# A graph network's last stage run on pairs of row blocks, and its first edge layer summed into two tables instead of four

## What was changed

The number of tables of the first edge layer goes from four to two; so do the clears, the loads of the tensor-product stage, and the additions there. The last stage works on pairs of blocks, with four sets of buffers (two pairs) moved to another tile. Gathers of a pair wait for the transposes of the pair that used their buffers, and for VectorE's first read of it. TensorE multiplies a pair and then transposes the next one; ScalarE evicts the next pair before it takes the root of this one; loads of `basetab` and stores are issued by SyncE.

```diff
-ACC0 = 4
+ACC0 = 2
...
-        gain = sb("gain", [P, 2, 4])
-        fidx = sb("fidx", [P, 2], i32)
+        gain = sb("gain", [P, 2, 4, 2])
+        fidx = sb("fidx", [P, 4], i32)
...
-        lasts = room(zz, 400, 2 * DM).rearrange("p (r d) -> p r d", r=2)
-        base = room(zz, 1300, 2 * MAPS).rearrange("p (r d) -> p r d", r=2)
-        result = room(zz, 2724, 2 * D).rearrange("p (r d) -> p r d", r=2)
-        lastT = room(zz, 1700, 2 * 4 * P).rearrange("p (r d) -> p r d", r=2)
+        lasts = room(arena, 0, 4 * DM).rearrange("p (r d) -> p r d", r=4)
+        base = room(arena, 1800, 4 * MAPS).rearrange("p (r d) -> p r d", r=4)
+        result = room(arena, 2500, 4 * D).rearrange("p (r d) -> p r d", r=4)
+        lastT = room(arena, 3200, 4 * 4 * P).rearrange("p (r d) -> p r d", r=4)
...
+        def pairs_of_blocks(eng, body):
+
+            looped(eng, (NB // 2 - 1) // 2, lambda i: (body(2 * i, i, 0), body(2 * i + 1, i, 1)))
+            body(NB // 2 - 1, (NB // 2 - 1) // 2, 0)
...
             looped(sp, EB - 1, totals_out)
             totals_out(EB - 1, True)
             store_total(SLOTS - 1, 3)
-            for s in range(2):
-                sp.wait_ge(f_st[s], 16 * (NB // 2))
+            sp.wait_ge(e_acc, SLOTS + 1)
+
+            def load_base(h, s):
+                sp.dma_start(base[:, 2 * s:2 * s + 2, :],
+                             basetab[bass.ds(2 * P * h, 2 * P), :].rearrange("(b p) d -> p b d", p=P)).then_inc(f_base[s], 16)
+
+            def store_blocks(h, i, s):
+                sp.wait_ge(f_out, h + 1)
+                sp.dma_start(out[bass.ds(2 * P * h, 2 * P), :].rearrange("(b p) d -> p b d", p=P),
+                             result[:, 2 * s:2 * s + 2, :]).then_inc(f_st[s], 16)
+
+            def store_and_load(h, i, s):
+                store_blocks(h, i, s)
+                load_base(h + 2, s)
+
+            load_base(0, 0)
+            load_base(1, 1)
+            PB = NB // 2
+            looped(sp, (PB - 3) // 2, lambda i: (store_and_load(2 * i, i, 0), store_and_load(2 * i + 1, i, 1)))
+            store_and_load(PB - 3, None, 0)
+            store_blocks(PB - 2, None, 1)
+            sp.wait_ge(f_out, PB)
+            sp.dma_start(out[N - TAILB - P:N - TAILB, :], result[:, 0, :]).then_inc(f_st[0], 16)
+            sp.dma_start(out[N - TAILB:N, :], result[0:TAILB, 1, :]).then_inc(f_st[0], 16)
+            sp.wait_ge(f_st[0], 16 * (PB // 2 + 2))
+            sp.wait_ge(f_st[1], 16 * (PB // 2))
...
-            def last_totals(h):
-                for s in range(2):
-                    n = 2 * h + s
-                    wait(pool, f_out, n - 1)
-                    nc.gpsimd.tensor_copy(fidx[:, s:s + 1], lastrow[:, bass.ds(n, 1)]).then_inc(f_idx, 1)
-                    pool.wait_ge(f_idx, n + 1)
+            def last_totals(h, i, s):
+                wait(pool, f_T, h - 1)
+                wait(pool, f_v, 7 * (h - 2) + 1)
+                nc.gpsimd.tensor_copy(fidx[:, 2 * s:2 * s + 2], lastrow[:, bass.ds(2 * h, 2)]).then_inc(f_idx, 1)
+                pool.wait_ge(f_idx, h + 1)
+                for b in range(2):
+                    r = 2 * s + b
                     plain(pool)
-                    pool.indirect_dma_start(lasts[:, s, :], None, acctab,
-                                            bass.IndirectOffsetOnAxis(ap=fidx[:, s:s + 1].bitcast(u32), axis=0)
+                    pool.indirect_dma_start(lasts[:, r, :], None, acctab,
+                                            bass.IndirectOffsetOnAxis(ap=fidx[:, r:r + 1].bitcast(u32), axis=0)
                                             ).then_inc(f_row[s], 16)
 
-            looped(pool, NB // 2, last_totals)
+            pairs_of_blocks(pool, last_totals)
...
-                nc.vector.tensor_tensor(pair[0:NP, :], agg[0:NP, b, 0:2 * D], agg[0:NP, b, 2 * D:4 * D],
-                                        ALU.add).then_inc(c_pair, 1)
-                dve.wait_ge(c_pair, n + 1)
-                nc.vector.tensor_tensor(ac[0:NP, b, :], pair[0:NP, 0:D], pair[0:NP, D:2 * D], ALU.add).then_inc(c_prep, 1)
+                nc.vector.tensor_tensor(ac[0:NP, b, :], agg[0:NP, b, 0:D], agg[0:NP, b, D:2 * D], ALU.add).then_inc(c_prep, 1)
...
-            def finish(h):
-                for s in range(2):
-                    n = 2 * h + s
-                    m, g = bank[4 + s], gain[:, s, :]
-                    dve.wait_ge(f_row[s], 16 * (h + 1))
-                    nc.vector.tensor_scalar(g[:, 0:1], lasts[:, s, DM - 1:DM], 1.0, None, ALU.max).then_inc(f_v, 1)
-                    dve.wait_ge(f_v, 7 * n + 1)
-                    nc.vector.reciprocal(g[:, 1:2], g[:, 0:1]).then_inc(f_v, 1)
-                    dve.wait_ge(f_v, 7 * n + 2)
-                    dve.wait_ge(f_base[s], 16 * (h + 1))
-                    nc.vector.tensor_tensor(g[:, 2:3], g[:, 1:2], base[:, s, D:MAPS], ALU.mult).then_inc(f_v, 1)
-                    dve.wait_ge(f_v, 7 * n + 3)
-                    dve.wait_ge(f_mm, n + 1)
-                    nc.vector.tensor_scalar(g[:, 3:4], m[:, 0:1], g[:, 2:3], g[:, 2:3], ALU.mult, ALU.mult).then_inc(f_v, 1)
-                    dve.wait_ge(f_v, 7 * n + 4)
-                    wait(dve, f_out, n - 1)
...
-                    nc.vector.reciprocal(rstd[:, s:s + 1], sd[:, s:s + 1]).then_inc(f_v, 1)
-                    dve.wait_ge(f_v, 7 * n + 7)
-                    wait(dve, f_st[s], 16 * h)
-                    o = result[:, s, :]
-                    nc.vector.tensor_scalar(o[:, 0:S0], y[:, s, 0:S0], mv[:, s, 0:1], rstd[:, s:s + 1], ALU.subtract, ALU.mult)
-                    nc.vector.tensor_scalar(o[:, S0:D].rearrange("p (u k) -> p k u", k=3),
-                                            y[:, s, S0:D].rearrange("p (k u) -> p k u", k=3), mv[:, s, 0:1],
-                                            rstd[:, s:s + 1], ALU.subtract, ALU.mult).then_inc(f_out, 1)
-
-            looped(dve, NB // 2, finish)
+            def finish(h, i, s):
+                of = slice(2 * s, 2 * s + 2)
+                g = gain[:, s, :, :]
+                maps = [bank[4 + s][:, MAPS * b:MAPS * (b + 1)] for b in range(2)]
+                dve.wait_ge(f_row[s], 32 * (i + 1))
+                nc.vector.tensor_scalar(g[:, 0, :], lasts[:, of, DM - 1], 1.0, None, ALU.max).then_inc(f_v, 1)
+                dve.wait_ge(f_v, 7 * h + 1)
+                nc.vector.reciprocal(g[:, 1, :], g[:, 0, :]).then_inc(f_v, 1)
+                dve.wait_ge(f_v, 7 * h + 2)
+                dve.wait_ge(f_base[s], 16 * (i + 1))
+                nc.vector.tensor_tensor(g[:, 2, :], g[:, 1, :], base[:, of, D], ALU.mult).then_inc(f_v, 1)
+                dve.wait_ge(f_v, 7 * h + 3)
+                dve.wait_ge(f_mm, h + 1)
+                for b in range(2):
+                    last = nc.vector.tensor_scalar(g[:, 3, b:b + 1], maps[b][:, 0:1], g[:, 2, b:b + 1], g[:, 2, b:b + 1],
+                                                   ALU.mult, ALU.mult)
+                last.then_inc(f_v, 1)
+                dve.wait_ge(f_v, 7 * h + 4)
+                wait(dve, f_out, h)
+                for b in range(2):
+                    last = nc.vector.scalar_tensor_tensor(out=y[:, b, :], in0=maps[b][:, 1:MAPS], scalar=g[:, 3, b:b + 1],
+                                                          in1=base[:, 2 * s + b, 0:D], op0=ALU.mult, op1=ALU.add)
+                last.then_inc(f_v, 1)
+                dve.wait_ge(f_v, 7 * h + 5)
+                for b in range(2):
+                    last = nc.vector.bn_stats(st6[:, b, :], y[:, b, :])
...
+                last.then_inc(f_var, 1)
+                dve.wait_ge(f_sd, h + 1)
+                nc.vector.reciprocal(rstd[:, :], sd[:, :]).then_inc(f_v, 1)
+                dve.wait_ge(f_v, 7 * h + 7)
+                wait(dve, f_st[s], 16 * i)
+                for b in range(2):
+                    o = result[:, 2 * s + b, :]
+                    nc.vector.tensor_scalar(o[:, 0:S0], y[:, b, 0:S0], mv[:, b, 0:1], rstd[:, b:b + 1], ALU.subtract, ALU.mult)
+                    last = nc.vector.tensor_scalar(o[:, S0:D].rearrange("p (u k) -> p k u", k=3),
+                                                   y[:, b, S0:D].rearrange("p (k u) -> p k u", k=3), mv[:, b, 0:1],
+                                                   rstd[:, b:b + 1], ALU.subtract, ALU.mult)
+                last.then_inc(f_out, 1)
+
+            pairs_of_blocks(dve, finish)
...
-            def output_maps(h):
-                for s in range(2):
-                    n = 2 * h + s
-                    pe.wait_ge(f_row[s], 16 * (h + 1))
-                    wait(pe, f_Ts, n - 1)
+            def transpose_f(h, i, s):
+                pe.wait_ge(f_row[s], 32 * (i + 1))
+                wait(pe, f_Ts, h - 1)
+                for r in range(2 * s, 2 * s + 2):
                     for c in range(4):
                         w = P if c < 3 else S0
-                        last = nc.tensor.transpose(bank[s][0:w, P * c:P * (c + 1)], lasts[:, s, P * c:P * c + w], ident[:, :])
```

(77 more changed lines are left out.)

## What the kernel has to compute

```python
def _L0_gnn_ref(node_features, edge_index, edge_attr_tensor, ...):   # first edge layer
    row, col = edge_index[0], edge_index[1]                          # src, dst
    e0, e1 = edge_attr_tensor[:, 3:4], edge_attr_tensor[:, None, :3]
    xj0, xj1 = _split(node_features[col])
    m0, m1 = _tp(xj0, xj1, e0, e1, wm000, wm011, wm101, wm110)
    d0, d1 = _lin(xj0, xj1, lm0, lm1)
    agg = jax.ops.segment_sum(_merge(m0 + d0, m1 + d1), row, num_segments=N)
    a0, a1 = _split(agg)
    x0, x1 = _split(node_features)
    u0, u1 = _tp(x0, x1, a0, a1, wu000, wu011, wu101, wu110)         # tensor product by node
    ud0, ud1 = _lin(x0, x1, lu0, lu1)
    return node_features + _merge(u0 + ud0, u1 + ud1)

def _L1_gnn_ref(x, node_attr, edge_scalars, edge_attr_sh, edge_src, edge_dst, ...):
    h = silu(edge_scalars @ (Wfc1 / 4))
    w0, w1, w2, w3 = split(h @ (Wfc2 / 8))
    f0, f1 = x0 @ Wl1_0 * a / 8, einsum('num,uv->nvm', x1, Wl1_1) * a / sqrt(32)
    ...                                      # mid0..mid3: products of w, f[edge_src] and sh
    n0, n1, n2, n3 = smean(mid0), smean(mid1), smean(mid2), smean(mid3)   # means by edge_dst
    scal, vec = concat(n0, n1), concat(n2, n3)
    alpha = scal @ Wa * a / sqrt(96)
    conv = concat(scal @ Wl2_s * a / sqrt(96), einsum('num,uv->nvm', vec, Wl2_v) * a / sqrt(96))
    return sc + alpha * conv

x = _layernorm(x + _L0_gnn_ref(x, stack([src, dst]), edge_attr_4, ...))
x = _layernorm(x + _L1_gnn_ref(x, node_vec1, edge_attr_16, edge_attr_4, src, dst, ...))
```

## The kernel as it stood

| | |
|---|---|
| time, median of 3 runs | 12,299.91 us (12,248.68 to 12,341.3) |
| profiled execution: time, span | 12,237.25 us, 12,234.7 us |
| busy share of the span | TensorE 84%, VectorE 72%, GpSimd 67%, ScalarE 35% |
| stretch 0 to 300 us (node maps) | TensorE busy 189.98, VectorE 17.26; granted clock 1.00; 169 GB/s |
| stretch 800 to 5,500 (first edge layer) | TensorE 3,874.61, GpSimd 3,819.90; granted clock 0.60 |
| stretch 5,700 to 7,900 (tensor product) | TensorE 1,978.30, VectorE 1,759.40; granted clock 0.64 |
| stretch 8,100 to 11,300 (second edge layer) | TensorE 3,031.56, VectorE 2,941.68; granted clock 0.91 |
| stretch 11,600 to 12,235 (last stage) | TensorE 322.68, VectorE 195.11, ScalarE 79.13; granted clock 0.52 |
| VectorE's waits for x in the node maps | 376.7 us before 50 copies |

### One profiled run, no edit

The page is one execution under the profiler, slowest core; times in us unless marked ns, Lnnn a source line. Parts: engine busy times, 40 slices in busy tenths (PEclk is TensorE's granted clock), DMA queues, the critical chain, the costliest instruction groups (busy, mean ns, idle before and its releaser), DMA issues. The chain is left out here.

```text
span 12234.7 us, 206103 instructions
## 1 busy us (share of the span) xinstructions
PE 10266.2 (84%) x46345; PEld 7814.7 (64%) x46345; DVE 8788.8 (72%) x27986; ACT 4336.5 (35%) x15405; POOL 8161.5 (67%) x7207
## 2 busy tenths in 40 slices
PE   6588888888888888888799999988889999999655
PEld 2277777777777777777678777777644444444333
DVE  0666666666666666666688888899769999999433
ACT  2100000000000000000266666677447777777311
POOL 0078888888888888888776566677447777777211
PEclk9965556666655655665676666677679999999655
DMA  5455555555555555555411111111257878888611
GB/s 169 146 110 111 111 111 112 111 112 111 111 111 111 110 110 110 110 111 110 90 30 29 28 28 29 29 32 32 53 154 216 217 217 215 216 217 200 93 53 51
DMA packets 985743, 1353.96 MB, mean 111 GB/s; under 512 B 278722, under 2 KB 803720, under 8 KB 985582
## 3 DMA queue, kind: packets, MB, share of 16 engines
q0 software_dynamic: 535008, 964.86, 39.7%
q1 hardware_dynamic: 402489, 357.41, 9.1%
q10 hardware_dynamic: 48212, 31.31, 0.9%
HBM read 865.67 MB, written 487.33 MB: 111 GB/s over the span
## 5 line engine op out<-in xcount | busy, mean ns | idle before, releaser
L1026 PE MATMUL weight<-shared 128*128 128x64 f32 (+2 forms) x16640 | 3744.8, 402 | 943.4 <-issue 700.4
L1026 PEld LDWEIGHTS weight<-shared 128*128 128x128 f32 x16640 | 3438.7, 297 | 1216.9 <-issue 1061.3
L474 POOL DMA_INDIRECT acc<-shared,sidx x1664 | 2757.7, 1657 | 518.8 <-issue 462.4
L522 POOL DMA_INDIRECT rectab<-shared x1666 | 1795.3, 1078 | 905.0 <-issue 861.0
L1261 ACT ACTIVATE shared<-weight 128x160 f32<-128x160 f32 x1664 | 506.1, 304 | 5091.5 <-PE weight L1026 5091.5
L549 POOL DMA_INDIRECT arena<-ftab,zz x1856 | 1766.8, 952 | 673.5 <-issue 550.4
L464 POOL DMA_INDIRECT arena<-prodtab,gidx x1664 | 1647.0, 990 | 681.2 <-issue 455.5
L1408 ACT ACTIVATE arena<-arena,zz 128x96 f32<-128x96 f32 x5568 | 1656.3, 363 | 580.9 <-DMA arena<-ftab,zz 568.3
L767 DVE SCALAR_TENSOR_TENSOR shared<-arena,shc 128x160 f32<-128x160 f32 x1664 | 642.9, 386 | 1629.6 <-DMA arena<-prodtab,gidx 1629.6
L1026 PE MATMUL bank<-WU,zzT 128*125 128x64 f32 x8000 | 1437.4, 343 | 259.1 <-ACT zzT L1261 257.3
L1026 PE MATMUL bank<-arena,zs 128*128 128x449 f32 x3712 | 1612.1, 557 | 17.5 <-DVE arena L952 17.4
(11 more groups left out here) (190 smaller groups left out, 14066.8 us busy)
## 6 DMA issues: line engine op xcount, KB each, us to landing
acctab<-zs SPq DMA_DIRECT2D x928, 224.5 KB
acc<-zeros SPq DMA_DIRECT2D x200, 156.2 KB
shared<-acc SPq DMA_DIRECT2D x400, 78.1 KB
arena<-ftab,zz POOLq DMA_INDIRECT x1856
rectab<-shared POOLq DMA_INDIRECT x1666
arena<-prodtab,gidx POOLq DMA_INDIRECT x1664, 3.5
acc<-shared,sidx POOLq DMA_INDIRECT x1664, 3.5
prodtab<-nout POOLq DMA_DIRECT2D x50, 531.2 KB, 6.5
```

Of the source, the lines that this page charges most:

```text
L474: pool.indirect_dma_start(acc[j % n], bass.IndirectOffsetOnAxis(ap=sidx[:, j:j + 1].bitcast(u32), axis=0), sums[:, j, 0:width], None, comp ...
L522: pool.indirect_dma_start(rectab, bass.IndirectOffsetOnAxis(ap=rows_i[:, b, t:t + 1].bitcast(u32), axis=0), recs[:, b, t, :], None).then_i ...
L1026: return nc.tensor.matmul(o, a, c, start=start, stop=stop)
```

## On the chip

Change in run time: -5.2%.

The changed kernel took 11,667.65 us (median of 4 runs, 11,637.99 to 11,682.28) against 12,308.99 us for the kernel before: a ratio of 0.9481, 95% interval 0.9439 to 0.9524. That is 641 us less, and lower than the range of the prediction. The two profiled executions, on which the rest rests, had spans of 12,234.7 and 11,656.1 us: 579 us apart.

The account below looks back on a forecast made before the run. The prediction took no engine as the last stage's bound, each block passing through all in turn. Sum: 12,300 - 280 (last stage) - 90 (start) - 10 (tensor product) = 11,920 us, range 11,780 to 12,070.

Parts of the forecast that it names:

- The chain: Last stage: each block passes through all engines in turn, 98 blocks about 735 us; new cycle 9.3 us per pair with handoffs.
- The step that failed: Last stage: granted clock is the low 0.52 and, at 84% busy, was expected to rise little.
- the term mis-sized: Last stage: 49 pairs take 455 us instead of about 735, so 280 us saved at the low clock.
- The tables at the start: Node maps: two clears instead of four bring SyncE to about 5.3 us, TensorE becomes the bound; 90 us saved.
- The adds: First edge layer: an add waits for the second before it, not the fourth; 3.5 us landing, 6.5 us allowed, no waiting.
- The addition taken from the tensor product: Tensor-product stage: an addition removed from VectorE, where TensorE is busier; 10 us saved.

## Looking back

### Why the prediction missed: the clock of the last stage

**Main cause of the outcome.** The kernel is 641 us faster, and most of that is the last stage: 741 us before, 287 after in the profiled executions. With the new last stage alone the kernel took 11,804.78 us, 488 less than before. The stage's gain has two halves. One is the order of work: with pairs, and the store and load on SyncE, but each pair's products still held until the pair before is normalised, the stage took 513 us at the same granted clock as before, 0.52, so 228 us came without any change of the clock (pairing, buffers and the move to SyncE were not tried one by one). The other 226 us came when the hold was absent: TensorE multiplies while VectorE normalises, its idle stretch in a pair falls from 3.0 to 1.3 us, and the clock goes to 0.94. Of these, 150 us are the clock: eight useless products per pair in the held-back kernel's idle stretch took its stage from 513 to 363 us at 0.97. The last 76 us, from 363 to 287, are the overlap at the high clock. At the low clock the overlap is worth about the same: a pair took 8.72 us with it and 10.33 without, 79 us over 49 pairs.

**The chain was read rightly.** The prediction said that a block waits in turn for evictions, products, normalising and ScalarE's two DMA issues, and that the new cycle is products, transposes and evictions of a pair. The trace of the changed kernel shows just this cycle, with the normalising beside it. At the low clock it was forecast at 9.3 us per pair; the one pair seen wholly at the low clock took 8.72, in an execution with the new last stage alone. For the old stage, 98 blocks of the 7.6 us that were read are 745 us and not the 735 put; it measured 741.

**The step that failed** is the sentence that the last stage stays at the low clock of 0.52, "at 84% busy I expect it to rise little". It rose to 0.94. A pair took 5.34 to 5.43 us at the high clock and 5.62 on average, and 48 such steps are 270 us, 287 with the stage's start and end, where 455 were forecast. That is the term mis-sized: 454 us saved, not 280. The share itself was read about rightly, for in the pair at the low clock TensorE worked 85% of the time. What failed is to conclude a clock from it, and the share was the only reason given. The traces show that a stage's busy share does not tell its clock: in the tensor product by node of the kernel before (6,100 to 8,600 us) TensorE was busy 2,263 of 2,500 us and had 0.69; in the new last stage it was busy 211.5 of 288 us and had 0.94.

With the products held back TensorE was busy 358 of 513 us and had 0.52. There it idled 3.0 us before each pair's products, and with the hold absent 1.3. The old stage, with the same work and 3.6 us of idling before the products, had 0.52; filled with useless products it had 0.89, and was 83 us shorter for more work. The Trainium skill says in "TensorE: Matmul & The Clock Gate", section "What's actually happening", that "the default state is throttled, and activity releases the throttle"; the two filled kernels agree, at 0.89 and 0.97 against 0.52. The forecast had treated the clock as nearly given, though the change itself takes idling away.

What decides the clock stays open beyond that. The hold and the useless products changed two things together, the length of TensorE's idle stretches and its busy share at a given clock (85% in the pair of 8.72 us, 72% in the held-back pair of 10.33). The length alone does not decide it either. The new last stage kept the high clock through most of its stretches of 1.3 us. In that tensor product only 3 of 359 idle stretches were longer than 1.0 us, and the clock still fell: eight records of the same products took 1.09 us and then, behind another stretch of 0.86 us, 1.83:

```profile
7002.77 1.09 PE L1026 MATMUL bank<-WU,zzT 128*125 128x64 f32 x8 [0.86 <-ACT zzT L1261]
...
7005.15 1.83 PE L1026 MATMUL bank<-WU,zzT 128*125 128x64 f32 x8 [0.86 <-ACT zzT L1261]
...
7007.61 1.79 PE L1026 MATMUL bank<-WU,zzT 128*125 128x64 f32 x8
```

**The tables at the start** were sized at 90 us and gave 110: with the two tables alone, the first gather of the first edge layer came at 497.4 instead of 608.4 us. The mechanism held. SyncE's clears of the tables no longer set the pace of the node maps: TensorE was busy 270 of 293 us there, where it was busy 279 of 404 before. A pair of tiles took 8.24 us on average before and 5.98 after, near the 5.9 that was read for TensorE, and 49 x (8.24 - 5.98) is 111 us; the 90 was an undersized count.

**The adds** with only two tables were forecast not to wait. They did not: 41.2 us of waits for an earlier add before, 21.3 after. That the layer would become shorter was not forecast. It took 5,363 to 5,382 us in four kernels with two tables and 5,412 to 5,429 in three with four, some 50 us less. The mean add went from 1,646 to 1,657 ns down to 1,616 to 1,627; 30 ns x 1,664 adds is 50 us. But the granted clock of the layer differed too, 0.60 to 0.62 with four tables and 0.63 to 0.64 with two, so that the adds are the cause is not shown, nor why an add is shorter.

**The addition taken from the tensor product** was put at 10 us and cannot be seen. That stage took 2,673 to 2,744 us with two tables and 2,701 to 2,815 with four. This scatter of one execution is also part of why the medians lie 641 us apart and the profiled executions 579.

The sum so missed by the last stage first (174 us), then by the first edge layer (about 50) and the start (20).

### What to carry to other kernels

Where a change takes idle time away from TensorE in a stage that ran at the low clock, work the sum out at both clocks (here 8.7 and 5.4 us per pair) and give each a chance, for the change may bring the clock itself. Neither the busy share of a stage nor the length of its idle stretches told the clock here. A few useless products in the idle stretch are a cheap test of whether the clock is what is missing. And look at an engine that evicts for another one and also issues DMAs that wait for the end of the chain: taking them off it was part of what brought 228 us here.

### What was not expected of the hardware

More work took less time, twice: 98 times eight useless products in the old last stage, 284.5 us of TensorE's time, made that stage 83 us shorter, and 48 times eight in the stage with the pairs held back, 114.0 us of its time, made that one 150 us shorter. And an indirect add of GpSimd took on average 30 ns less when the adds went to two tables instead of four, with a median of 1,578 ns in both; no run here tells why.
